# Layer 0 front: time weights on 128 partitions, norms queued in the weight stage, 16-bit norms by a converting transfer

### What does this kernel compute?

```python
xn = layernorm(x)                                   # 2048 x 1024 per core
# feed-forward: 4-bit pseudo-quantization in blocks of 32, of weight and activations
scale = 2 ** (floor(log2(amax_of_block)) - 2) * 2 ** (0.5 * tanh(4 * delta))
q = sign(xs) * fp4_round(clip(abs(xs), 0, 6))       # xs = x / scale
g = silu(einsum('bsd,od->bso', scale_x * q_x, scale_w * q_w) + bias)
# attention-like part: the time weights of the 32 heads
z = causal_conv4(xn @ W_in) + b_conv
s_raw = z[..., 2048:2080]                           # one value per head and time step
w_dec = exp(-softplus(decay_slopes) * (L - 1 - pos))
w_anc = exp(-softplus(anchor_slopes) * pos)
p_w = exp(clip(score_scale * s_raw, -20, 20)) * concat(w_dec, w_anc)
den = maximum(cumsum(p_w, axis=time), 1e-4)
re, im = cumsum(p_w * poly * cos) / den, cumsum(p_w * poly * sin) / den
```

### What does the change do?

- The time weights are laid out as 4 blocks of 512 time steps on 128 partitions (block j, head r on partition 32 j + r). The projection places each block by a 128-column slice of a zero-padded weight (32 matmuls of 512 columns, and 24 of 3 columns for the three steps ahead of each block). The sum over time is taken in each block, and one 32-bit matmul with a 0/1 matrix (`c_low`) adds the totals of the earlier blocks. Twelve transfers bring the results back to 32 rows of 2048; the barrier doesn't wait for them, their first readers do.
- The projection stands before the matmuls of the last pair but one.
- The sums of token pairs 0 and 1 and the norm of pair 0 are queued inside weight tile 3; small preparatory work moves from after the loop to behind weight tile 0, and the bias preparation stays after the weight tiles.
- The 16-bit norms are made from the 32-bit ones by a converting transfer on GpSimd's queue, instead of a second pass on ScalarE.
- The scale of each block of 32 is expanded by ScalarE into a full 16-bit tile (`pwx`), which VectorE's last multiply reads instead of a broadcast operand.

```diff
-    def barrier(self, name="ph"):
+    def barrier(self, name="ph", but=()):
+
+        but = [t[0] for t in but]
         for s in ["te", "act", "dve", "gp"] + self.slots:
-            if self.cnt(s):
+            if self.cnt(s) and s not in but:
...
-    c["c_negtime"] = tw
+    c["c_negtime"] = np.ascontiguousarray(
+        tw.reshape(32, 4, 512).transpose(1, 0, 2).reshape(128, 512))
+    low = np.zeros((4, 32, 4, 32), np.float32)
+    for r in range(32):
+        for j in range(4):
+            low[:j, r, j, r] = 1
+    c["c_low"] = low.reshape(128, 128)
...
+    wsr = np.zeros((128, 8, 224), np.float32)
+    wsr[:, :, 96:128] = W_in[:, 2048:2080].reshape(8, 128, 32).transpose(1, 0, 2)
+    h["l0_wsr"] = wsr.reshape(128, 8 * 224)
...
-    kb.barrier()
+    kb.barrier(but=kb.t_pw + kb.t_d2)
...
+    pwx = sb["sqd"][:].bitcast(BF16)
...
+    need("scalar", small["l0_slopes"], small["l0_deriv"])
+    t_dv = do("scalar", lambda e: e.activation(dv3[:, 0:3], dv3[:, 0:3], AF.Exp,
+                                            bias=0.0, scale=1.0))
+    t2 = do("scalar", lambda e: e.activation(svec[:, 7:8], svec[:, 5:6], AF.Exp,
+                                             bias=0.0, scale=1.0))
+    need("scalar", t2)
+    t_sp = do("scalar", lambda e: e.activation(svec[:, 7:8], svec[:, 7:8], AF.Ln,
+                                               bias=1.0, scale=1.0))
+
...
-            do("vector", lambda e: e.tensor_scalar(
+            t_w = do("vector", lambda e: e.tensor_scalar(
                 out=pwq[:], in0=amax, scalar1=0.25, scalar2=None, op0=ALU.mult))
+            need("scalar", t_w)
+            t_x = do("scalar", lambda e: e.activation(
+                pwx.rearrange("p (b k) -> p b k", k=32),
+                pwq[:].unsqueeze(2).broadcast_to([128, 64, 32]), AF.Identity,
+                bias=0.0, scale=1.0))
...
-        mul = (scl if wide else pwq[:]).unsqueeze(2).broadcast_to([128, 64, 32])
-        t = do("vector", lambda e: e.tensor_tensor(
-            out.rearrange("p (b k) -> p b k", k=32),
-            q1[:].rearrange("p (b k) -> p b k", k=32), mul, ALU.mult))
+        if wide:
+            t = do("vector", lambda e: e.tensor_tensor(
+                out.rearrange("p (b k) -> p b k", k=32),
+                q1[:].rearrange("p (b k) -> p b k", k=32),
+                scl.unsqueeze(2).broadcast_to([128, 64, 32]), ALU.mult))
+        else:
+            need("vector", t_x)
+            t = do("vector", lambda e: e.tensor_tensor(out, q1[:], pwx, ALU.mult))
         return t_free, t
...
                 scale=L[:, 10 + _j:11 + _j]))
-        need("scalar", *t_xnt[b])
-        for j in range(2):
-            t = do("scalar", lambda e, _j=j: e.activation(
-                xn_st[b][:, _j * D:(_j + 1) * D],
-                xt[n % 3][:, _j * D:(_j + 1) * D],
-                AF.Identity, bias=L[:, 12 + _j:13 + _j],
-                scale=L[:, 10 + _j:11 + _j]))
+        need("gpsimd", t_f, *t_xnt[b])
+        t = dma("gpsimd", f"s_xn{b}", lambda e: e.dma_start(
+            out=xn_st[b][:], in_=xnf[b][:]))
+        t_xns[b] = t
         if n + 3 < 4 + NP:
-            t_xt[n + 3] = load_pair(n + 3, t)
-        kb.t_xt_last = t
+            t_xt[n + 3] = load_pair(n + 3, t_f)
+        kb.t_xt_last = t_f
...
+    def first_norm():
+        shift(0)
+        normalize(0)
+        moments(1)
+
+    t_xq = [[None, None], [None, None]]
+    t_wq = []
+    need("vector", t_facw)
+    for n in range(4):
+        b = n % 2
+        need("vector", *t_xq[b])
+        if n == 3:
+            stats(0)
+            stats(1)
+        t_free, t_q = quant(xt[n % 3][:], xq_st[b][:], n,
+                            facw[:, n * 64:(n + 1) * 64], True, t_xt[n],
+                            (lambda: moments(0)) if n == 3 else None,
+                            first_norm if n == 3 else None)
+        if n == 3:
+            shift(1)
+        t_xt[n + 3] = load_pair(n + 3, t_free)
...
+        if n > 0:
+            continue
+        need("vector", t_dv)
...
+        t_dvp = do("tensor", lambda e: e.matmul(PS[:, 3584:3587], ones1[:],
+                                                dv3[:, 0:3], start=True, stop=True))
...
+        need("vector", small["l0_theta_r"], small["l0_wy"], small["l0_ns"])
+        do("vector", lambda e: e.tensor_scalar(
+            out=sb["thd"][:], in0=sb["thd"][:], scalar1=float(1.0 / (2 * np.pi)),
+            scalar2=None, op0=ALU.mult))
+        for j in range(8):
+            do("vector", lambda e, _j=j: e.tensor_scalar(
+                out=sb["wyb"][:, _j * 128:(_j + 1) * 128],
+                in0=wy_f[:, _j * 128:(_j + 1) * 128], scalar1=nsr[:, _j:_j + 1],
+                scalar2=None, op0=ALU.mult))
...
+    need("gpsimd", t_facw)
+    t_low = dma("gpsimd", "s_low", lambda e: e.dma_start(
+        out=low, in_=H["c_low"][:, :]))
...
-    for p in range(2):
-        stats(p)
-        moments(p)
-        shift(p)
-    normalize(0)
+    def project_time():
+
+
+        need("tensor", t_srw, *t_xnt[0], *t_xnt[1])
+        for k, (o, q0, w) in enumerate(((2048, 0, 512), (2560, -3, 3))):
+            for j in range(k, 4):
+                for dc in range(8):
+                    f = (lambda e, _o=o, _w=w, _d=dc, _j=j, _q=j * 512 + q0, _k=k:
+                         e.matmul(
+                             PS[:, _o:_o + _w],
+                             srw[:, _d * 224 + 96 - 32 * _j:_d * 224 + 224 - 32 * _j],
+                             xn_fm[:, _d * T + _q:_d * T + _q + _w],
+                             start=(_j == _k and _d == 0), stop=(_j == 3 and _d == 7)))
+                    t = do("tensor", f) if (j, dc) == (3, 7) else kb.op("tensor", f)
+        return t
+
     for p in range(NP):
         if p + 1 < NP:
             normalize(p + 1)
         quantize(p)
+        if p == NP - 1:
+            t_z = project_time()
         if p >= 1:
             ffn(p - 1)
 
 
-    sr_z = qa[0:32, 0:T + 3]
-    sr_c = xnf[0][0:32, :]
-    negt = xt[0][0:32, :]
-    sr_d = xt[1][0:32, :]
+    WT = 512
+    sr_z = qa[:, 0:WT + 3]
+    sr_c = xnf[0][:, 0:WT]
+    negt = xt[0][:, 0:WT]
+    sr_d = xt[1][:, 0:WT]
+    pw_r, dh, dl = (sb["wgu0"][:, 2048 + k * WT:2048 + (k + 1) * WT] for k in range(3))
...
-    do("vector", lambda e: e.tensor_copy(sb["pw_bf"][:], sr_c))
-    t = do("vector", lambda e: e.tensor_tensor_scan(
+    t_scan = do("vector", lambda e: e.tensor_tensor_scan(
         sr_d, sr_c, sr_c, 0.0, ALU.add, ALU.bypass))
+    t_w = do("vector", lambda e: e.tensor_copy(pw_r, sr_c))
+
+    need("tensor", t_scan, t_low)
+    t = do("tensor", lambda e: e.matmul(PS[:, 3072:3073], low, sr_d[:, WT - 1:WT],
+                                        start=True, stop=True))
+    need("vector", t)
+    t = do("vector", lambda e: e.tensor_copy(lst[:, 0:1], PS[:, 3072:3073]))
     need("vector", t)
     t = do("vector", lambda e: e.tensor_scalar(
-        out=sr_d, in0=sr_d, scalar1=1e-4, scalar2=None, op0=ALU.max))
+        out=sr_d, in0=sr_d, scalar1=lst[:, 0:1], scalar2=1e-4,
+        op0=ALU.add, op1=ALU.max))
     need("vector", t)
     t = do("vector", lambda e: e.scalar_tensor_tensor(
         out=sr_d, in0=sr_d, scalar=256.0 * 1e-5, in1=sr_d,
         op0=ALU.mult, op1=ALU.mult))
     need("vector", t)
-    t = do("vector", lambda e: e.tensor_copy(sb["d2"][0:32, :], sr_d))
+    t = do("vector", lambda e: e.tensor_copy(dh, sr_d))
     need("vector", t)
-    kb.t_pw = do("vector", lambda e: e.tensor_tensor(
-        sb["d2"][32:64, :], sr_d, sb["d2"][0:32, :], ALU.subtract))
+    t_d = do("vector", lambda e: e.tensor_tensor(dl, sr_d, dh, ALU.subtract))
+
+
+    def rows(name, dst, r0, src, after):
+        need("sync", after)
+        return [dma("sync", f"s_{name}{j}", lambda e, _j=j: e.dma_start(
+            out=dst[r0:r0 + 32, _j * WT:(_j + 1) * WT],
+            in_=src[_j * 32:(_j + 1) * 32, :])) for j in range(4)]
+
+    kb.t_pw = rows("pw", sb["pw_bf"], 0, pw_r, t_w)
+    kb.t_d2 = rows("dh", sb["d2"], 0, dh, t) + rows("dl", sb["d2"], 32, dl, t_d)
...
+        need("tensor", *kb.t_pw)
...
-            need("tensor", t_mfree[0])
+            need("tensor", t_mfree[0], *kb.t_d2)
...
+            need("gpsimd", *kb.t_pw, *kb.t_d2)
```

More of the change, by code:

```diff
@@ L197, in host_l0_inputs @@
     wc = inputs["L0_attn_w_conv"].reshape(4, 2080)
-    h["l0_wconv_sr"] = np.ascontiguousarray(wc[:, 2048:2080].T)
+    h["l0_wconv_sr"] = np.ascontiguousarray(np.tile(wc[:, 2048:2080].T, (4, 1)))
     h["l0_bconv_r"] = np.ascontiguousarray(
         inputs["L0_attn_b_conv"][:2048].reshape(16, 128).T)
-    h["l0_bconv_sr"] = np.ascontiguousarray(
-        inputs["L0_attn_b_conv"][2048:2080].reshape(32, 1))
-    h["l0_slopes"] = np.ascontiguousarray(np.concatenate(
+    h["l0_bconv_sr"] = np.ascontiguousarray(np.tile(
+        inputs["L0_attn_b_conv"][2048:2080].reshape(32, 1), (4, 1)))
+    h["l0_slopes"] = np.ascontiguousarray(np.tile(np.concatenate(
         [inputs["L0_attn_decay_slopes"], inputs["L0_attn_anchor_slopes"]]
-    ).reshape(32, 1))
```

(117 more changed lines are left out.)

### Where does the old version spend its time?

The page is one execution under the profiler, slowest core; times in us unless marked ns, Lnnn a source line. Parts: engine busy times, 40 slices in busy tenths (PEclk is TensorE's granted clock), DMA queues, the critical chain, the costliest instruction groups (busy, mean ns, idle before and its releaser), DMA issues.

```text
span 2323.5 us, 23414 instructions; the slowest of 8 cores (2310.9 to 2323.5 us)
## 1 busy us (share of the span) xinstructions
PE 1659.8 (71%) x7445; PEld 652.5 (28%) x7445; DVE 1365.6 (59%) x1789; ACT 1248.8 (54%) x1441; POOL 174.0 (7%) x244
## 2 busy tenths in 40 slices
PE   0066456767656655689999987985678888677786
PEld 0022122222212211244444432332543333112222
DVE  8788589999888889634330045155754444233443
ACT  1474288888788788511111132132436666877762
POOL 1000033233100000000000000000110000000000
PEclk9988777777777776889999998998559999887897
DMA  7553311111132211645511031011121010210132
GB/s 163 113 104 59 56 17 28 17 24 21 30 55 58 50 31 36 184 78 90 92 28 28 1 55 18 1 23 18 33 47 19 15 18 13 43 37 19 37 91 100
DMA packets 103696, 113.23 MB, mean 49 GB/s; under 512 B 80148, under 2 KB 80564, under 8 KB 101496
## 3 DMA queue, kind: packets, MB, share of 16 engines
q1 hardware_dynamic: 91192, 71.05, 12.4%
q0 software_dynamic: 12384, 40.69, 11.4%
HBM read 115.96 MB, written 16.81 MB: 57 GB/s over the span
## 4 chain that ended last, share of the span: by engine, by line
PE 41%; DVE 22%; ACT 20%; issue 14%; DMA 2%; DVEq 0%; ACTq 0%; SPq 0%; POOL 0%; POOLq 0%
PE PS L1384 10%; PE PS L1437 5%; DVE cs L929 3%; PE PS L1938 3%; PE PS L1614 3%; PE PS L1900 3%; ACT wgu L1913 2%; PE PS L793 2%; PE PS L1992 2%; ACT pt L1913 2%; PE PS L824 2%; PE PS L1036 2%; DVE rt L1530 2%; PE PS L1806 2%; PE PS L970 2%
## 5 line engine op out<-in xcount | busy, mean ns | idle before, releaser
L1384 PE MATMUL PS<-xn_fm,wgu 128*128 128x512 bf16 x1024 | 223.1, 381 | 0.0
L959 PE MATMUL PS<-sq,bones 128*128 128x512 bf16 x256 | 93.6, 505 | 122.2 <-ACT sq L942 122.2
L1913 ACT ACTIVATE pt<-PS,negb 128x1024 bf16<-128x1024 f32 (+2 forms) x128 | 122.0, 985 | 54.7 <-PE PS L1900 45.5
L1913 ACT ACTIVATE wgu<-PS,negb 128x1024 bf16<-128x1024 f32 (+2 forms) x128 | 122.2, 989 | 52.6 <-PE PS L1900 41.7
L929 DVE TENSOR_TENSOR_SCAN cs<-vr,carr 128x1024 bf16<-128x1024 bf16 x64 | 147.5, 2336 | 0.0
L793 PE MATMUL PS<-xn_fm,wz 128*128 128x512 bf16 x512 | 127.1, 405 | 28.5 <-SPq L111 26.3
L929 DVE TENSOR_TENSOR_SCAN cs<-vr 128x1024 bf16<-128x1024 bf16 x64 | 143.5, 2274 | 0.0
L1394 ACT ACTIVATE rl<-PS 128x1024 bf16<-128x1024 f32 x32 | 32.8, 1024 | 199.4 <-PE PS L1384 199.4
L1806 PE MATMUL PS<-RQ,wgu 128*128 128x512 bf16 x512 | 129.0, 398 | 10.7 <-DVE RV L1781 8.1
L1384 PEld LDWEIGHTS PS<-xn_fm,wgu 128*128 128x128 bf16 x1024 | 100.6, 98 | 122.0 <-issue 2.5
L942 ACT ACTIVATE sq<-cs 128x1024 bf16<-128x1024 bf16 x128 | 127.7, 1045 | 5.9 <-DVE cs L929 4.9
(11 more groups left out here) (304 smaller groups left out, 3243.0 us busy)
## 6 DMA issues: line engine op xcount, KB each, us to landing
wz<-l_wz POOLq DMA_DIRECT2D x32, 384.0 KB, 5.5
xt<-x SPq DMA_DIRECT2D x8, 1024.0 KB, 7.0
wgu<-l_wgu POOLq DMA_DIRECT2D x8, 1024.0 KB, 11.7
wgu<-l_wproj POOLq DMA_DIRECT2D x32, 256.0 KB, 4.0
RQ<-x SPq DMA_DIRECT2D x16, 512.0 KB, 4.9
out<-RQ SPq DMA_DIRECT2D x16, 512.0 KB, 3.8
xres<-x SPq DMA_DIRECT2D x10, 512.0 KB, 5.9
x<-sgt SPq DMA_DIRECT2D x10, 512.0 KB, 2.6
```

The source lines that it names most:

```text
L959: t = do("tensor", lambda e, _s=s2, _r=r: e.matmul(PM[:, _s * 512:(_s + 1) * 512], bones[:], sq[_r][k][:, _s * 512:(_s + 1) * 512], start= ...
L1384: g = (lambda e, _w=w, _f=f, _d=dc, _b=bb, _t=tt: e.matmul(PS[:, _b + _f * 512:_b + (_f + 1) * 512], _w[:, _d * 512 + _f * 128:_d * 512 + ...
L1913: e.activation(pt[_g][:, 0:_o], PS[:, _b:_b + _o], AF.Exp, bias=sb["negb2"][:, _h:_h + 1], scale=0.125))
```

### How long did it take before?

| | |
|---|---|
| time, median of 3 | 2322.49 us (2320.9 to 2364.42) |
| the profiled execution's own time | 2325.06 us |
| its span on the slowest core (cores: 2310.9 to 2323.5) | 2323.5 us |
| mean granted TensorE clock, die 0 / die 1 | 0.847 / 0.846 |
| busy share of the span: PE, DVE, ACT, POOL | 71%, 59%, 54%, 7% |
| chain that ended last: PE, DVE, ACT, issue, DMA | 41%, 22%, 20%, 14%, 2% |

### What did the forecast say?

The prediction took layer 0's front, with a barrier behind it, to bound the gain: 11 us at the start, 10 in the loop and 19.5 in the tail, 40.5 in sum. Less one or two kept back, 2283 us, range 2267 to 2301.

### What happened to the run time?

The edit saved 1.2% of the run time.

| kernel | time, us | against the kernel before of the same comparison |
|---|---|---|
| before | 2324.11 | |
| after | 2297.06 | 0.9882 (0.9856 to 0.9908) |

27 us (1.2%) are gained, inside the range and 12 to 14 us short of the forecast 2283. In the profiled executions the spans of the eight cores were 2310.9 to 2323.5 us before and are 2285.4 to 2293.9 after (medians 2319.1 and 2289.7). The kernel before took 2322.5, 2322.6 and 2324.7 us in the three comparisons behind this document, so two kernels of different comparisons can be compared to about 2 us.

What follows compares the result with a forecast made beforehand.

Steps and rivals of the forecast that it cites:

- Barrier behind the front: Until about 269 us each core works on layer 0's front, before a barrier; time saved there should come off the total.
- Tail: Last quantization's end to the next stage's first matmul: 27 us instead of 46.7, with the chain on 128 partitions; 19.5 gained.
- Start: First quantization begins at 81 us and takes 15 instead of 21, so the second starts near 96; 11 us gained.
- Loop: Seven more token tiles: 15.0 us each instead of 16.4, VectorE's last multiply falling from 2.29 to about 1.23; 10 us gained.
- ScalarE becomes the next limit: In the loop, ScalarE loses two conversions of 1.23 us, gains an expansion of about 1.9, nearly keeps its load and limits next.
- The way to the other side: Converting transfers hold up loads and transposes: seven tiles take 28 us each, kernel near 2373; slower by over 2% 0.03.

### Why was the prediction right, and where its sum was off?

The forecast was 2283 us (2267 to 2301), by three terms: 11 us at the start, 10 in the loop, 19.5 in the tail. Measured were 2297.06 us against 2324.11, a ratio of 0.9882 (0.9856 to 0.9908), and in the medians of the cores -1.1, +8.9 and +20.0 us. The main cause of the gain is the tail, 20.0 of the front's 27.8 us; the shortfall is the start.

- **Barrier behind the front, so its gain is the kernel's: right.** The next stage starts 27.8 us earlier, and the rest of the kernel takes 2048.3 us after and 2048.4 before.
- **Tail, 27 us from the last quantization to the next stage instead of 47: right, 27.0 measured.** Two changes share it, and no run separates them. The projection now ends before the last quantization, so the 12.3 us between the quantization and the chain of the time weights are gone. The chain on 128 partitions of 512 elements takes VectorE 12 us of work instead of 29.5 on 32 partitions of 2048; but it now waits 9.1 us for its exponential instead of 3.4, and SyncE's transfers take back 4.3. With the projection and the 128 partitions alone, put into the kernel before, the distance is 27.2 us and the kernel takes 2312.5 us instead of 2324.7, with the costs of the small work moved to the start included. Inside the term errors cancelled, which was luck: the projection took 7.65 us and not 11, the chain 12 and not 10, and about 4 us were missed. SyncE issues eight transfers of 0.62 us each between VectorE's last results and the barrier that it also runs; that the barrier does not wait for their landing does not save their issue. With the transfers issued behind the barrier the distance from VectorE's end to the first matmul was 1.9 us instead of 6.2.
- **Start, the first token tile takes 15 us instead of 21, 11 us gained: this step failed.** It took 27.3 us (81.4 to 108.7). I had followed ScalarE and VectorE, and not the order in SyncE's queue. The first norm, pulled forward, put its transposes there ahead of the load of the third token pair, and they wait for the converting transfer. On the slowest core the load's buffer was free at 66.8 us and the load was issued at 89.3; the sums of that pair sit in the middle of the first token tile, which stood still for 10.5 to 13.7 us over the cores. With the load issued first the second tile started at 96.1 us, where I had put it, and the kernel took 2287.1 us, 8.3 less than the changed kernel in comparable runs.
- **What the start would have given was overrated all the same.** With the load first only 8.1 of 12.5 us reach the end of the loop. On six of eight cores the first feed-forward matmul starts about 5 us later than on the other two, behind the transposes of the first quantized tile, and the third tile waits 7.3 to 8.3 us for the SiLUs, norm and sums behind them. Part of the delay is again the order in SyncE's queue, part a longer issue, and why the issue is longer on these cores is open.
- **Loop, 15.0 us per tile, 10 us gained: near, 15.2 and 8.9.** A tile without a wait takes 14.4 us instead of 15.5, and two waits of 3.2 and 2.2 us remain, where there were 3.8 and 3.4. VectorE's last multiply, 2.29 to 1.23 us, gives seven times 1.07 = 7.5, the shorter waits the rest. The gain needs both parts of the change: with the scales as a broadcast operand again the loop took 116.3 us and the kernel 2308.2, with the conversion back on ScalarE the loop took 113.5, against 115.3 before and 106.4 with both. That ScalarE becomes the next limit is nearly so: its round takes 14.2 us against VectorE's 14.4, and with the conversion on it 16.4. The two waits that remain are not its load but its order: the sums stand behind SiLUs that wait for TensorE.
- **The way to the other side, converting transfers that hold up loads and transposes in each tile: it happened once, not eight times.** With the conversion back on ScalarE the start was 3.9 us shorter and the loop 7.1 us longer, and the kernel took 2298.5 us.

With the load first and the row transfers behind the barrier the kernel took 2281.6 us, next to the forecast of 2283. That is in part luck: its front gains 11.4 us at the start, 5.1 in the loop and 24.1 in the tail where 11, 10 and 19.5 were forecast.

The Trainium skill, page "DMA: Bandwidth & Descriptors", section "Issuing engines are not separate DMA queues", says that transfers issued from different engines run on the same 16 DMA engines and interleave, and that issuing from several engines saves only the sequencer's time, "usually small relative to the DMA itself". The first part agrees with the DMA share, 0.50 to 0.67 in the loop's middle with the conversions on GpSimd's queue. The second holds here for one transfer, 0.62 us of issue beside a median of 1.9 us to the landing of a row transfer, but not for what the sequencer cost the kernel: its place in its program, behind a wait, cost the start some 12 us, and eight issues in a row ahead of the barrier cost the tail 4.

### What carries over to other kernels?

When work is pulled forward, follow what it puts into every queue, the one that issues the transfers too: an issuing engine goes in program order, and a transfer whose source is late holds all that stand behind it, also those whose buffers have long been free. Put loads ahead of transposes that wait for something. Issue nothing on the queue that runs a barrier between the last result and the barrier, even if the barrier does not wait for it to land. And where two engines are near each other's load, a change that relieves one of them shows little: here the shorter multiply or the relieved ScalarE alone changed the loop by 1.8 us gained and 1.0 lost, both together gained 8.9.

### What did the runs show of the hardware that was not expected?

- The converting transfer of one tile pair (32-bit to 16-bit, on chip, 512 KB as counted by the profile) landed 9.5 us after its issue at the first tile (median 5.9 us over all eight on the slowest core, 8.8 for the two from 75 to 100 us), and a transpose of half a pair's norms 5.1 in that window; as a source for transposes it is late by more than the 2.46 us of ScalarE that it replaces.
- The issue of a pair of transposes takes SyncE 2.6 us at the least and up to 6.7 in the kernel after (97.2 us, slowest core), and all that stands behind it waits as long. The longest ones fall where the DMA engines are busy (0.81 and 0.89 of the time of the two longest), but that is not enough: pairs went in 2.6 us at a share of 1.01 and 1.05 too, with the third pair's load first.
- A scan over 512 elements takes 1.23 us on 128 partitions and one over 2048 elements 4.41 us on 32: 3.6 times for the same number of values.
